# A GRU's update gate summed over three partial groups instead of four, with the input share seeded into the first

## The edit

The number of groups of gate Z falls from four to three. The input share goes into group 0, where the products of the first part of the state are added, instead of into a group of its own. ScalarE seeds a step with two copies instead of one: the input share into group 0 (128x16) and zeros into groups 1 and 2 (128x32). The first matmul of a step no longer starts the sum afresh: all products of gate Z are added to what lies in the bank. One matmul of zeros before the first step starts the bank. The first step's input share is still written by VectorE, at its new place. VectorE's reduction reads 128x48 instead of 128x64 elements.

```diff
--- before.py
+++ after.py
@@ -56,7 +56,7 @@
     GROUPS = 4
     GC = T * B // GROUPS
     PARTS = 3
-    Z_GROUPS = PARTS + 1
+    Z_GROUPS = PARTS
     R, Z, G = 0, 1, 2
     GATE_ORDER = (R, Z, G)
     EPS = 1e-8
@@ -310,9 +310,10 @@
 
             def seed_z(parity, j):
 
-                nc.scalar.activation(
-                    z_rec_bank[:, 0:KC * Z_GROUPS * B].rearrange("p (m g b) -> p m g b", m=KC, g=Z_GROUPS)[:, :, PARTS, :],
-                    z_in[:, parity, :, j, :], ACT.Copy).then_inc(z_seeded, 1)
+                groups = z_rec_bank[:, 0:KC * Z_GROUPS * B].rearrange("p (m g b) -> p m g b", m=KC, g=Z_GROUPS)
+                nc.scalar.activation(groups[:, :, 0, :], z_in[:, parity, :, j, :], ACT.Copy)
+                nc.scalar.activation(groups[:, :, 1:Z_GROUPS, :], zeros[:, 0:KC * (Z_GROUPS - 1) * B].rearrange(
+                    "p (m g b) -> p m g b", m=KC, g=Z_GROUPS - 1), ACT.Copy).then_inc(z_seeded, 1)
 
             def seed_gate(parity, gate, k):
 
@@ -326,6 +327,7 @@
                     nc.scalar.activation(scan_add(k, t).rearrange("p (b i) -> p b i", i=3)[:, :, 0::2],
                                          h_scanned(k, (t - 1) % SLOTS).unsqueeze(2).to_broadcast([P, B, 2]), ACT.Copy)
 
+            act.wait_ge(zeros_ready, 1)
             act.wait_ge(wide_ready, 1)
             act.wait_ge(lin_ready, 1)
             for i in range(2 * KC):
@@ -482,7 +484,7 @@
             modulate(2)
             dve.wait_ge(in0_ready, 1)
             for m in range(KC):
-                at = (m * Z_GROUPS + PARTS) * B
+                at = m * Z_GROUPS * B
                 seed = nc.vector.tensor_scalar(z_rec_bank[:, at:at + B], z_bank[:, m * BC:m * BC + B],
                                                bias_z[:, m:m + 1], None, ALU.add)
             seed.then_inc(z_seeded, 1)
@@ -726,6 +728,10 @@
             lin_tiles(1)
             lin_tiles(2)
 
+            pe.wait_ge(d_sq_ready, 1)
+            nc.tensor.matmul(z_rec_bank[:, 0:KC * Z_GROUPS * B], zeros[:, 0:P], zeros[:, 0:KC * Z_GROUPS * B],
+                             start=True, stop=True, skip_group_check=True)
+
             pe.wait_ge(ld_win, 16)
             pe.wait_ge(bias_ready, 1)
             pe.wait_ge(x1_ready, 1)
@@ -780,7 +786,7 @@
                     for k in range(KC):
                         for wp in range(PARTS):
                             mm = rec(z_rec_bank[:, m * Z_GROUPS * B:(m * Z_GROUPS + PARTS) * B], Z, m, k, wp,
-                                     h_parts(k, before, 0, PARTS), m == 0 and k == 0 and wp == 0)
+                                     h_parts(k, before, 0, PARTS))
                 mm.then_inc(rec_z, 1)
 
 
```

## The computation

```python
x = x + modulated_linear(x, cond, weight)      # L0
x = x + gru(x, cond)                           # L1, h0 = cond; B = 8, T = 256, C = 256
# the recurrence, 256 steps:
Z = sigmoid(xz + H @ Whz.T + bhz)
R = sigmoid(xr + H @ Whr.T + bhr)
H_tilda = tanh(xh + R * H @ Whh.T + bhh)
H = Z * H + (1.0 - Z) * H_tilda
Y = H @ Whq.T + bhq
```

## The kernel as it stood

| what | value |
|---|---|
| time, median of 3 (lowest to highest) | 635.29 us (635.19 to 636.91) |
| the profiled execution: its time, its span | 637.65 us, 635.9 us |
| mean granted TensorE clock of the span | 0.527 |
| PE busy | 624.7 us (98%) |
| PEld (weight loads) busy | 566.6 us (89%) |
| DVE (VectorE) busy | 465.4 us (73%) |
| ACT (ScalarE) busy | 279.5 us (44%) |
| POOL (GpSimd) busy | 4.5 us (1%) |

### Its profile

The page is one execution under the profiler, slowest core; times in us unless marked ns, Lnnn a source line. Parts: engine busy times, 40 slices in busy tenths (PEclk is TensorE's granted clock), DMA queues, the critical chain, the costliest instruction groups (busy, mean ns, idle before and its releaser), DMA issues.

```text
span 635.9 us, 40091 instructions
## 1 busy us (share of the span) xinstructions
PE 624.7 (98%) x16890; PEld 566.6 (89%) x16890; DVE 465.4 (73%) x3794; ACT 279.5 (44%) x2119; POOL 4.5 (1%) x11
## 2 busy tenths in 40 slices
PE   8999999999999999999999999999999999999987
PEld 3589999999999999999999999999999999999976
DVE  3888777776777777777777777777677777767776
ACT  2244444444444444444444444444444444444443
POOL 0200000000000000000000000000000000000000
PEclk9955555555555555555555555555555555555555
DMA  7000000000000000000000000000000000000000
GB/s 265 2 4 4 5 12 5 3 13 4 13 4 13 4 5 12 5 12 5 11 6 4 13 4 13 4 5 12 5 12 5 12 5 4 12 4 13 4 12 12
DMA packets 7176, 8.87 MB, mean 14 GB/s; under 512 B 1618, under 2 KB 5458, under 8 KB 6996
## 3 DMA queue, kind: packets, MB, share of 16 engines
q1 hardware_dynamic: 6416, 6.03, 3.0%
q10 hardware_dynamic: 580, 0.28, 0.2%
HBM read 4.21 MB, written 2.10 MB: 10 GB/s over the span
## 4 chain that ended last, share of the span: by engine, by line
PE 93%; DVE 4%; ACT 1%; DMA 1%; issue 1%; DVEq 0%
PE chunk_bank L691 53%; PE z_rec_bank L691 13%; PE chunk_bank L668 12%; PE z_bank L668 6%; PE y_bank L653 6%; PE chunk_bank L700 2%; DMA x<-x_cm 1%; PE chunk_bank L605 1%; DVE lin L404 1%; DVE r_hidden L538 1%; DVE hidden L584 1%; DVE r_hidden L542 0%; DVE r_hidden L546 0%; ACT scan_mul L343 0%; DVE xs L397 0%
## 5 line engine op out<-in xcount | busy, mean ns | idle before, releaser
L691 PE MATMUL chunk_bank<-r_hidden,w_part 128*128 128x8 bf16 x6144 | 206.3, 169 | 0.2
L691 PEld LDWEIGHTS chunk_bank<-r_hidden,w_part 128*128 128x128 bf16 x6144 | 184.7, 105 | 19.5 <-issue 0.6
L343 ACT ACTIVATE scan_mul<-z_pre 128x16 f32<-128x16 f32 x256 | 57.2, 224 | 196.8 <-DVE z_pre L550 196.8
L691 PEld LDWEIGHTS chunk_bank<-hidden,w_part 128*128 128x128 bf16 x3072 | 102.8, 104 | 30.8 <-DVE hidden L584 6.0
L691 PE MATMUL chunk_bank<-hidden,w_part 128*128 128x8 bf16 x3072 | 125.2, 173 | 4.4 <-DVE hidden L584 3.9
L691 PE MATMUL z_rec_bank<-hidden_parts,w_part 128*128 128x24 bf16 x3072 | 121.6, 181 | 0.1
L691 PE MATMUL chunk_bank<-hidden_parts,w_part 128*128 128x8 bf16 x3072 | 117.8, 168 | 0.0
L538 DVE TENSOR_TENSOR r_hidden<-r_bank,hidden 128x8 f32<-128x8 f32 x256 | 42.6, 166 | 97.0 <-ACT r_bank L341 95.3
L691 PEld LDWEIGHTS z_rec_bank<-hidden_parts,w_part 128*128 128x128 bf16 x3072 | 103.3, 104 | 0.2 <-DVE z_rec_bank L486 0.2
L691 PEld LDWEIGHTS chunk_bank<-hidden_parts,w_part 128*128 128x128 bf16 x3072 | 101.5, 104 | 0.0
L584 DVE TENSOR_TENSOR_SCAN hidden<-scan_mul,r_bank 128x24 f32<-128x24 f32 x256 | 52.0, 203 | 58.0 <-ACT r_bank L346 52.2
(11 more groups left out here) (92 smaller groups left out, 801.5 us busy)
## 6 DMA issues: line engine op xcount, KB each, us to landing
x<-x_cm SPq DMA_DIRECT2D x4, 512.0 KB, 8.1
out_cm<-result SPq DMA_DIRECT2D x15, 128.0 KB, 2.2
w_rec<-w_rec_cm SPq DMA_DIRECT2D x1, 768.0 KB, 8.5
w_in<-w_in_cm SPq DMA_DIRECT2D x1, 768.0 KB, 10.2
w_mod<-w_mod_cm ACTq DMA_DIRECT2D x1, 256.0 KB, 5.7
w_out<-w_out_cm SPq DMA_DIRECT2D x1, 256.0 KB, 10.6
out_cm<-result SPq DMA_DIRECT2D x1, 64.0 KB, 2.5
out_cm<-result SPq DMA_DIRECT2D x2, 32.0 KB, 1.9
```

The source lines that it names most:

```text
L343: nc.scalar.activation(scan_mul[:, :, 2::3], z_pre[:, :, :], ACT.Sigmoid, scale=-1.0)
L691: return nc.tensor.matmul(cols, w_part[wp][:, gate, k, m * P:(m + 1) * P], moving, start=first, stop=True, skip_group_check=True)
```

## Expected

The prediction took a loop of latencies, not TensorE's throughput, to bound the steps. From 635.3 us it took 2.7 us for the shorter reduction and counted nothing for the added copy and matmul: 632.6 us, range 630.8 to 635.4 us.

## Measured

The edit hardly moved the run time (-0.27%).

The changed kernel takes 635.12 us (median of 22 runs, 633.14 to 636.62), the kernel before, in runs taken with it on the same chip, 636.71 us (634.91 to 638.85). The ratio is 0.9973, with a 95% interval of 0.9964 to 0.9982: faster by 0.27%, or 1.7 us by the ratio, where 2.7 us were forecast. Against the three runs that the forecast started from (635.29 us) the median falls by 0.2 us only; the ratio, from runs side by side, is the measure.

The account below looks back on a forecast made before the run.

Parts of the forecast that it names:

- The reduction falls by about 15 ns: VectorE's reduction for gate Z reads 48 elements instead of 64, at an estimated 0.9 ns each, so about 15 ns less.
- The sigmoid of gate Z holds the first tanh, by 10 to 12 ns a step: On ScalarE gate Z's sigmoid stands ahead of the tanh; only what TensorE does not hold counts, some 10 to 12 ns.
- the G side: Stretch from the first G product to the tanh, 0.75 us, taken as some 12 ns longer than the R stretch.
- the R side: Stretch from the first R product to the R sigmoid, 0.74 us, with the same number and order of products.
- The second copy costs nothing: ScalarE's added copy of zeros comes after the seed; the two copies for the scan still fit, so nothing was counted.
- the matmul of zeros: One added matmul at the start, beside long products, counted as nothing.
- The feared stretch of the scan by ScalarE's write: Second copy writes PSUM while the scan reads it: 20 ns a step, 5.1 us, giving 637.7 us; chance of slower 0.07.
- 256 x 10.5 ns = 2.7 us: Gain over 256 steps from the shorter reduction, counting some 10 to 12 ns a step that TensorE does not hold.
- the loop: Latencies taken to bound each step: R products, sigmoid, R*H, G products, tanh, scan, and back; gate Z joins at ScalarE.
- The start of the sum, 635.3 us: Time of the kernel before, from which the forecast subtracted its 2.7 us gain.

## Afterwards

### Why the forecast had the direction right and the gain too large

The main cause of the measured gain of 0.27% is that ScalarE's sigmoid for gate Z no longer holds up the first tanh of a step, which stands behind it in ScalarE's order: that tanh and the scan that uses it come 12.4 ns sooner after the first of gate G's products on TensorE. The cause of the missing half is the other chunk of channels. The state is kept in two chunks of 128 channels, each with its own tanh and scan, and TensorE takes each chunk in three bf16 parts. Chunk 1's tanh, the second of the step, is held by TensorE and did not move (842.7 ns after the first G product before, 843.0 after); through it the third part of the new state's chunk 1 came to hold gate R's products of the next step, which gave back 5.8 ns. The step fell from 2352.4 to 2347.1 ns, 256 x 5.3 ns = 1.4 us, inside the 1.1 to 2.3 us of the measured interval around 1.7 us.

- **The reduction falls by about 15 ns: right.** It fell from 217 to 200 ns. The Trainium skill, page "VectorE: DVE Perf Modes", section "Specifications", gives VectorE's clock as 0.96 GHz. At one element a cycle 16 elements would be 16.7 ns, an estimate by that page; the trace's 17 ns agrees.
- **The sigmoid of gate Z holds the first tanh, by 10 to 12 ns a step: the cause right, the size met in part by luck.** Before, the tanh started 122 ns behind the sigmoid, in every step averaged (121 to 124); after, 131 ns behind it, and it now follows TensorE, 229.8 ns behind the weight load of the last product that it needs instead of 236.7. The forecast set the G side some 12 ns above the R side; by the averages it was 8.9 ns (741.7 against 732.8), and only 6.7 of them went. The other 5.7 ns came from something that the forecast did not have: the tanh itself shrank from 168 to 162 ns. Together that is 12.4 ns.
- **The second copy costs nothing: right; the matmul of zeros was not tested alone.** With the copy taken away the step was 2346.5 ns against 2347.1; with the same copy added to the kernel before, the time was 1.0000 of before (0.9986 to 1.0015). The feared stretch of the scan by ScalarE's write did not occur: the second scan was 191 ns long in the changed kernel without any copy, and 179 ns with the copy in the kernel before. For the matmul of zeros there is only this: the first reduction after the change began at 26.2 us, and at 25.8 to 27.3 us in four kernels without it (the kernel before, the same with a copy added in two ways, and the same with one product left out).
- **"256 x 10.5 ns = 2.7 us": the step that failed.** The forecast followed one chunk round the loop: first tanh, first scan, R products. But the first R sigmoid needs both chunks of the state. Its 20th product needs the third part of chunk 1, which comes out of the second tanh, the second scan and two subtractions. Before the change this part was 6.6 ns ahead of TensorE: VectorE started the last subtraction for it 277.4 ns after the first R product, and from there it takes 219.6 ns until TensorE can load for it (289.4 to 509.0 after the change, where TensorE waits), which makes 497.0, and TensorE came to it at 503.6. The change made the R products start 12 ns sooner against a chunk 1 that stood still, so that 12.0 - 6.6 = 5.4 ns of wait came out of it; 5.8 ns were measured at the sigmoid. Another 1.2 ns went in small shifts of other links, no more than such averages scatter. The term was 5.3 ns a step, not 10.5.
- **Shown by a test, not only by the sum.** With one G product for chunk 1 left out of the changed kernel, the second tanh came 28 ns sooner, the R products went back from 738.6 to 731.8 ns and the step fell to 2340.2 ns: 12.2 ns under before, somewhat more than the 10.5 of the forecast. The time was 0.9957 of before (0.9941 to 0.9973), 2.7 us. The same product left out of the kernel before changed nothing (0.9998 of before, 0.9987 to 1.0009).
- **The start of the sum, 635.3 us, was too low as well.** It was the median of three runs; the 22 runs of the same kernel have a median of 636.71 us. Of the 2.5 us between the forecast 632.6 and the measured 635.12 us, 1.4 us are this and the rest the smaller gain.

What stays open: the spans of the two first traces differ by 2.4 us, of which the steps explain 1.2 us; the rest lies mainly in the start, where the first reduction began at 24.4 to 27.3 us over the traces, and why it varies was not looked into.

### What to carry to other kernels

A loop that carries its state in two chunks has two paths round it, and a gain on one counts only up to the slack of the other. Before multiplying nanoseconds by 256 steps, follow the last part of the last chunk as well: here its slack could be read from the trace of before alone. From the start of the last subtraction to the weight load that needs it the state took 503.6 - 277.4 = 226.2 ns. The same subtraction for R*H, on which TensorE does wait in the kernel before, took 219.7 ns to its weight load (285.3 to 505.0 ns after the first G product), so the state had some 6.5 ns to spare. In the same way the 236.7 ns from the last weight load to the tanh, against 229.2 ns to gate R's sigmoid, puts what gate Z held back at the tanh at some 7 ns and not 12. Average the links over many steps of one trace: that separates 5 ns of 2350, where the measured times of one kernel scatter by 3 to 4 us.

### What the runs showed of the hardware

A late input can show in a VectorE record as a longer instruction and not as a later start. The second scan started 120 to 121 ns behind the first in every kernel. It took 178 to 179 ns in the kernel before, where its end stood 236 ns behind the end of the tanh that feeds it, and 191 to 192 ns in the changed kernel, where that tanh came 13 ns later against the first scan; its end stood 237 ns behind the tanh's end again, as the end of the first scan did (236 ns). With the tanh 28 ns sooner it was back at 178 ns. The lengthened record looks like contention with the ScalarE copy beside it, and was not.

The Trainium skill, page "Perfetto Trace Analysis", section "Per-instruction lifecycle: what the profiler-reported window actually captures", puts the reported start of a VectorE instruction behind its wait and behind the start of its prefetch. The trace does not contradict the order (the second scan starts 58 ns before and 45 ns after the change behind the end of the tanh that feeds it, the first 32 ns), but it shows that such a window need not have the instruction's own length: 178 and 192 ns for one operation and one shape.

The first tanh took 168 ns when it followed gate Z's sigmoid by 122 ns, and 162 ns when it followed by 131 ns. Nearness alone does not lengthen a ScalarE instruction: the second tanh took 162 ns both 101 to 108 ns behind the first and, with one G product left out of the kernel before, 73 ns behind it.
